# The second rows of x loaded ahead of wq, in a kernel on eight cores

## What was changed

The load of the second 256 rows of x is issued ahead of the load of wq instead of behind it. Nothing else differs.

```diff
             x_load(0)
             sp.dma_start(ident, a["cst"][:, 0:P]).then_inc(ident_in, 16)
+            x_load(1)
             w_load(0)
-            x_load(1)
             w_load(1)
             sp.dma_start(cst[:, P:NCOLS], a["cst"][:, P:NCOLS]).then_inc(cst_in, 16)
             w_load(2)
```

## The program it belongs to

```python
def retention(x):                       # x: layernormed, 8 heads of 64
    q, k, v = x @ Wq + bq, x @ Wk + bk, x @ Wv + bv
    attn = softmax(sum_d(q * k) * 64 ** -0.5, over heads)
    state_t = decay * state_(t-1) + (1 - decay) * attn[..., None] * v_t     # decay = sigmoid(alpha)
    out = (q * states + sigmoid(q * aug_param)) @ Wo + bo
    return layernorm(out) * ln_scale + ln_bias

def slots_and_experts(x):               # 16 slots, 16 experts, F = 1024
    o = slot_query + mha(slot_query, x, x)          # each slot reads all rows
    h = layernorm(o)
    o = o + (silu(h @ W1 + b1) * silu(h @ Wg + bg)) @ W2 + b2     # one expert per slot
    return mha(x, o, o)                              # each row reads the slots

x = x + layernorm(retention(layernorm(x)))
x = x + layernorm(slots_and_experts(layernorm(x)))
```

## The kernel as it stood

| | before |
|---|---|
| median of 3 runs | 220.71 us (218.88 to 232.67) |
| profiled execution, its own time | 221.44 us |
| span of the profiled execution, slowest core (1) | 219.7 us |
| spans of the other cores | 213.4 to 218.1 us |
| mean granted TensorE clock, core 1 | 0.965 |
| TensorE matmul, busy share of the span | 86% |
| VectorE / ScalarE / GpSimd | 47% / 30% / 25% |
| moved by DMA | 56.93 MB, mean 259 GB/s |
| DMA in the 20th of 40 slices (about 104 to 110 us) | 2 GB/s |
| chain that ended last: TensorE / DMA | 48% / 33% |
| of these, DMA of expert pieces | 29% |
| of these, DMA of x | 4% |

### Its profile

One profiled execution on the slowest core, in us unless ns is written; L12 is line 12 of the kernel. 1 busy time (PEld: TensorE's weight loads), 2 busy tenths in 40 slices (PEclk: granted clock), 3 DMA queues, 4 the chain that ended last, 5 costly groups with the idle time before them and its releaser, 6 DMA issues.

```text
span 219.7 us, 3532 instructions; the slowest of 8 cores (213.4 to 219.7 us)
## 1 busy us (share of the span) xinstructions
PE 188.0 (86%) x1347; PEld 129.9 (59%) x1347; DVE 103.3 (47%) x263; ACT 65.8 (30%) x156; POOL 54.3 (25%) x83
## 2 busy tenths in 40 slices
PE   2389989999999999798899999999493697779992
PEld 2369875888888878577664333526330084446981
DVE  4194792377927999965526222311800050000743
ACT  2344461024441634885310120171321000000142
POOL 1061674005842579572000000000000000000223
PEclk9999995899999999999999999999999589999998
DMA  5999999929949649999059999999999999990002
GB/s 119 276 308 337 332 331 322 307 85 283 321 166 269 283 127 324 289 324 332 2 145 207 374 343 328 346 318 358 339 324 354 343 337 346 269 387 13 0 3 96
DMA packets 11222, 56.93 MB, mean 259 GB/s; under 512 B 1202, under 2 KB 2996, under 8 KB 5444
## 3 DMA queue, kind: packets, MB, share of 16 engines
q1 hardware_dynamic: 11204, 56.70, 79.1%
HBM read 56.17 MB, written 0.52 MB: 258 GB/s over the span
## 4 chain that ended last, share of the span: by engine, by line
PE 48%; DMA 33%; DVE 8%; POOL 4%; issue 3%; ACT 2%; SPq 1%; POOLq 0%; DVEq 0%
DMA slot<-in_experts 29%; PE bank L1156 11%; PE bank L1398 6%; PE bank L1198 5%; DMA x<-in_x 4%; PE bank L1207 3%; PE bank L1330 3%; PE bank L1249 3%; POOL small L451 2%; PE bank L1272 2%; PE bank L1233 1%; PE bank L1219 1%; PE bank L1195 1%; PE bank L1434 1%; PE bank L1500 1%
## 5 line engine op out<-in xcount | busy, mean ns | idle before, releaser
L1398 PE MATMUL bank<-slot,small 128*1 128x512 f32 x248 | 29.9, 620 | 5.5 <-DMA slot<-in_experts 5.4
L1156 PE MATMUL bank<-wx 128*128 128x512 f32 (+1 forms) x114 | 25.6, 374 | 1.0 <-DVE wx L802 1.0
L524 POOL TENSOR_TENSOR slots<-small,cst 128x128 f32<-128x128 f32 x2 | 0.8, 412 | 90.4 <-ACT small L748 90.4
L1156 PEld LDWEIGHTS bank<-wx 128*128 128x128 f32 x114 | 19.2, 196 | 4.4 <-DVE wx L796 1.4
L1398 PEld LDWEIGHTS bank<-slot,small 128*1 128x1 f32 x248 | 5.6, 83 | 25.9 <-issue 17.4
L1330 PE MATMUL bank<-cst 128*128 128x128 f32 x143 | 19.4, 277 | 0.5 <-DVE small L1051 0.5
L451 POOL TENSOR_TENSOR small<-small 128x2 f32<-128x2 f32 (+1 forms) x19 | 13.7, 723 | 21.6 <-DVE small L784 12.3
L1330 PEld LDWEIGHTS bank<-cst 128*128 128x128 f32 x143 | 15.8, 143 | 4.6 <-issue 4.4
L1030 DVE COPY g_sb<-bank 128x512 f32<-128x512 f32 x4 | 2.8, 692 | 30.8 <-PE bank L1398 30.8
L1434 PE MATMUL bank<-slot,small 128*1 128x256 f32 x240 | 14.8, 378 | 2.4 <-DMA slot<-in_experts 2.4
L1249 PE MATMUL bank<-wo,q 128*128 128x256 f32 x64 | 15.9, 381 | 0.0
(11 more groups left out here) (244 smaller groups left out, 326.3 us busy)
## 6 DMA issues: line engine op xcount, KB each, us to landing
slot<-in_experts SPq DMA_DIRECT2D x45, 1024.0 KB, 18.6
half<-in_experts SPq DMA_DIRECT2D x4, 512.0 KB, 20.7
slots<-in_wqkv SPq DMA_DIRECT2D x3, 512.0 KB, 9.2
x<-in_x SPq DMA_DIRECT2D x4, 256.0 KB, 8.8
slot<-in_experts SPq DMA_DIRECT2D x2, 512.0 KB, 29.4
wo<-in_wo SPq DMA_DIRECT2D x1, 512.0 KB, 10.5
result<-slots SPq DMA_DIRECT2D x4, 128.0 KB, 1.7
slots<-in_d_wq SPq DMA_DIRECT2D x1, 256.0 KB, 7.7
```

Of the source, the lines that this page charges most:

```text
L1156: ins = nc.tensor.matmul(dst, wt[:, k, cols], r[:, k], start=n == 0, stop=n == 3 * KC - 1)
L1398: ins = nc.tensor.matmul(bank[2 * w + n][32 * j:32 * j + 1], hcur[:, part, e:e + 1], mats[j // 2][:, j % 2], start=part == 0, stop=part == ...
```

## Forecast, written ahead of the run

The prediction took wq's landing, then TensorE's chain and the experts' loads, to bound the kernel. +2.2 us less 0.65 us gave about +1.5 us at the first projection, 1 to 1.5 us at the end: 221.9 us, between 219.0 and 224.8.

## Timing with the edit

Slower: a run takes 0.62% more time than it did.

| | before | after |
|---|---|---|
| median of 21 runs | 221.13 us | 222.66 us |
| ratio, after to before | | 1.0062, 95% interval 1.0034 to 1.009 |
| profiled execution: span of the slowest core | 219.7 us | 221.1 us |
| mean of the eight cores: first cast of wq starts | 8.11 us | 9.10 us |
| mean of the eight cores: first projection starts | 12.59 us | 13.48 us |

The changed kernel is slower by 0.62%, 1.4 us. In some executions of either kernel the cores of a die show a lower granted clock and the time is up to 234 us; the ratio leaves these out. The last two lines are the starts of L627 and L1156 in the timelines of all eight cores, averaged.

What follows compares the result with a forecast made beforehand.

Steps and rivals of the forecast that it cites:

- Step 1: At the first projection: wq, landing at 8.13 us, leads the chain, so what is moved ahead of it costs time.
- step 3: On VectorE before the first projection: statistics of the second rows no longer delay the low part of x, saving about 0.65 us.
- Step 2: In the load queue: wq lands at about 10.3 us, 2.2 us later, shifting ScalarE's four steps, the transposes and the copy.
- the sum at the first projection: At the first projection: +2.2 us for the later wq less 0.65 us on VectorE, about +1.5 us.
- Step 4: Behind the first projection: later readers of x find it early and gain nothing, since that projection comes first on TensorE.
- Step 5: From TensorE's chain through the experts' loads: all shifts with the start, so the end moves by about 1 to 1.5 us, 0.6%.
- The way to a slower kernel: Before the transposes: TensorE idles some 6 us; half clock for 10 us of projections would lose about 5 us, giving 226 us.

## Afterwards

### Why the prediction was right, and which of its terms were mis-sized

**The main cause.** The change puts 256 KB ahead of wq in the queue, wq lands 0.99 us later (mean of eight cores), the first projection starts 0.89 us later, and what follows on TensorE hangs on it. The kernel became 0.62% slower (95% interval 0.34% to 0.9%). What shows it: with wk (512 KB) put ahead of wq instead, and x no earlier, wq's first cast came 1.97 us later, the first projection 1.93 us later, and the kernel took 1.0077 of its time. And with the queue untouched and ScalarE late by two or five extra casts, the first projection came 1.11 and 2.85 us later, and the spans of the cores whose mean granted clock was above 0.94 were 1.16 and 3.26 us longer (standard errors of the differences about 0.3 and 0.4 us). Within these errors a late start is handed on whole. The ratio of the slowest cores bears this out for five casts (1.0115, 95% interval 1.0003 to 1.0227) and not for two (0.996, 0.9898 to 1.0021).

The way a queue is drained agrees with this. By the Trainium skill, "DMA: Bandwidth & Descriptors", Queues, rings and completion order, each DMA engine consumes the descriptors of a queue in ring order. The runs agree: what stood ahead of wq delayed it in proportion to its bytes.

**Step 1: wq leads the chain, so what is put ahead of it costs time.** Right, though on the profiled core the chain of the kernel before ran through the second rows of x by the 0.65 us of step 3. ScalarE's list has the cast of wq at its head, and the rows of x that landed 4.7 us sooner wait behind it. With the steps on x moved ahead of wq on ScalarE and the second rows loaded early, the first projection started at 10.82 us instead of 13.48 us.

**Step 2: wq lands 2.2 us later.** Mis-sized: 1.23 us on the profiled core, 0.99 us on the mean. The step took the gap between the two landings on one core (2.35 us) as the price of the bytes between them, and by its own rule it would have been 2.35 us and not 2.2 us. That gap holds more than the transfer. On the other cores it was 0.95 to 1.9 us, and the two transfers did not end at the same time in the new order. The page of the profile had the better figure, the rate in the slices around the landing. The GB/s rows of the two pages (40 slices of 5.5 us), before and after:

```profile
GB/s 119 276 308 337 332 331 322 307 85 283 321 166 269 283 127 324 289 324 332 2 145 207 374 343 328 346 318 358 339 324 354 343 337 346 269 387 13 0 3 96
```

```profile
GB/s 111 248 308 334 328 345 336 316 259 279 279 228 301 46 245 326 252 305 259 0 225 278 309 316 332 356 323 339 342 345 335 344 345 318 309 277 3 0 3 95
```

256 KB (0.262 MB) at the 276 GB/s of the second slice are 0.95 us, by this estimate.

**Step 3: VectorE's block of 0.65 us, the statistics of the second rows, goes.** Right in kind, wrong in size. Its full length was there on the profiled core alone; of the others only core 7 had a part of it, 0.16 us. Timeline of the kernel before, core 0:

```profile
9.19 0.75 DVE L777 BATCH_NORM_STATS2 small<-x 128x6 f32<-128x256 f32 x2 [1.91 <-DMA x<-in_x]
...
11.12 0.69 DVE L796 TENSOR_TENSOR wx<-bank,wx 128x512 fp32r<-128x512 f32 x1 [0.61 <-ACT wx L554]
```

Here the second rows landed at 9.19 us and VectorE waited for ScalarE. The mean gain over eight cores is 0.10 us, from the lag between the copy's end and the low part. The two errors have opposite signs, so the sum at the first projection came out as +0.89 us instead of +1.5 us. The block is real where the second rows are late enough: loaded behind wk, with wq on time, they moved the first projection to 14.10 us.

**Step 4: early second rows gain nothing behind the first projection.** Right, and by the reason named: TensorE comes to them behind the first projection. They were normalized by 14.88 us on core 1, and TensorE took them at 15.05 us without a wait. A second gate stands close behind. ScalarE normalizes them at 13.15 us, as against 13.09 us before (L549), though they landed 3 us earlier: its list has `alpha_tanh` ahead of them, which waits for the constants until 12.5 us, and the cast of wk. With the steps on x ahead of wq on ScalarE the first projection came sooner, and there TensorE waited 1.23 us for them.

**Step 5: the shift reaches the end.** Right in that a late start is handed on; that the size came out is in part luck. From the last output products to the experts' first matmul it is 41.79 us in both traces of core 1. From the projections at 16 us to that matmul every core of both kernels took 97.3 to 97.6 us, once the cost of its stretches at half clock is taken off. The forecast of 1 to 1.5 us at the end holds the measured 1.4 us, but it was worked out from a start later by 1.5 us, and the start gives only 0.9 us, and at 16 us only 0.4 us, since TensorE ran the steps behind the first projection in less time. The interval of the ratio reaches from 0.75 to 2.0 us, and the spans of the cores with a mean clock above 0.94 are 1.09 us longer. So between 0.2 us (1.09 less the 0.89 of the first projection) and 1.0 us (1.4 less the 0.4 at 16 us) of the cost has no cause shown. In the one profiled execution of each kernel the stretches at half clock ahead of the experts cost 0.64 us more after the change, and the experts' part took 0.57 us longer (102.24 against 101.67 us, means of eight cores). Whether the change brings either about stays open.

**The way to a slower kernel** that was priced, TensorE idle for 6 us before the transposes and then slow for long, did not come. The wait was 4.48 us (4.10 before), as the identity matrix also landed later on this core (start of TensorE's first work, L1335, at 4.51 against 3.66 us), and the transposes behind the first projection were quicker than before, 0.60 against 1.06 us.

### What to carry to other kernels

The price of moving a transfer ahead of another is its bytes over the rate that the page of the profile shows in that slice, and not the gap between two landings on one core; and a wait seen on the profiled core has to be looked up on all cores before it is put in the sum. When an engine's list begins with work on the transfer that lands last, loading something else sooner costs time, and the list is what to look at. But a lead won at the first gate was worth only a seventh at the second here (2.66 us, then 0.36 us), and nothing at 22 us, so follow the chain past the next wait before pricing it.

### What the runs showed of the hardware

A granted clock of 1.00 in a view need not be a reading. The traces' first entry for the granted clock begins at 12.7 to 17.1 us on the eight cores before and at 13.6 to 16.2 us after, and for the time ahead of it the views print 1.00. On core 1 it begins at 16.4 us before and 14.9 us after. Four transposes of the same shape took 1.06 us before, at 14.56 us, ahead of that entry, and 0.60 us after, at 15.05 us, behind it. TensorE had been idle for over 4 us before its second group of work in both. The Trainium skill, "TensorE: Matmul & The Clock Gate", Part 1, says that the throttled state is the default and that activity releases it. The traces agree: equal work takes little more than half the time once the first entry, at 1.00 (2.4 GHz), has begun.

An operation on VectorE can be three times as long beside one of GpSimd. On core 1 the normalization of one tile (L791, 128x256) took 0.41 us before, when it began at 13.09 us ahead of GpSimd's subtraction (from 13.26 us), and 1.37 us after, beside it. Neither held TensorE up here. Kernel after, timeline, core 1:

```profile
13.32 2.69 POOL L462 TENSOR_TENSOR wx<-slots,wx 128x512 fp32r<-128x512 f32 x2 [3.50 <-ACT wx L632]
...
13.51 1.37 DVE L791 TENSOR_SCALAR xn<-x,small 128x256 f32<-128x256 f32 x1
```
